# One context bank for two head groups: values of head pairs side by side, one copy, one transposition and one normalisation for both

## The chip, the cores and the metric

The kernel runs on the eight cores of one Trainium2 chip, as one program that each core executes on its own share of the inputs. The metric is device time in microseconds (us) of the slowest core. Each core has TensorE (PE; its weight loads are listed apart as PEld), VectorE (DVE), ScalarE (ACT), GpSimd (POOL) and SyncE (SP), which here issues the DMAs.

## The reference, cut to what matters

A layer norm, then a four-layer transformer encoder with 16 heads of 8 dimensions and a relative position term, beside a linear layer with a LoRA product; after that a second attention with 16 heads of 64 dimensions and a mixture of 8 experts. The change lies in the attention of the four-layer part:

```python
def _attn(xn, Wq, bq, Wk, bk, Wv, bv, Wo, bo, u):
    B, S, _ = xn.shape
    sh = lambda t: t.reshape(B, S, N_HEAD, HEAD_DIM).transpose(0, 2, 1, 3)
    q = sh(xn @ Wq.T + bq)
    k = sh(xn @ Wk.T + bk)
    v = sh(xn @ Wv.T + bv)
    ...
    p = jax.nn.softmax(scores, axis=-1)
    ctx = jnp.einsum('bhqk,bhkd->bhqd', p, v).transpose(0, 2, 1, 3).reshape(B, S, D_MODEL)
    return ctx @ Wo.T + bo
```

The input is 2 x 1024 x 128; attention is causal over 1024 tokens.

## The kernel before

A core holds all 1024 tokens of one batch element in the four-layer part. Tokens go in 4 chunks of 256 queries (`c`), heads in 4 groups of 4 (`g`); a unit `u` is one layer, chunk and group (64 units, `UNITS`), and chunk `c` has `2(c+1)` key tiles of 128, so the 16 units of a layer have 80 key tiles and the four layers 320. Scores are made twice. The steps of a unit, with the names that the program's plan gives them:

- **A** (lines 1083 to 1092): scores with queries on the partitions, into one of three shared PSUM banks (`bank`); DVE takes their maxima (`mxa`, `mxb`, line 1470). **MS**, **M**, **M2**: POOL splits the maxima in two bf16 parts, PE transposes them, DVE copies them (`nm`) and a DMA puts them under the queries.
- **B** (lines 1116, 1122): scores again, keys on the partitions, the maximum already subtracted; ACT takes the exponential (`prob`, line 916).
- **PV** (line 1142), one step per key tile: four matmuls, one per head of the group, stationary `vst` (8 value columns and a column of ones, f32), moving `prob` (256 or, in the last key tile, 128 queries). Each head has a strip of 32 columns of the array and writes 9 of 32 partitions of the one context bank `ctxb`. An f32 matmul has two instructions in the trace, so a PV step has 8, and 320 steps 2560. The array is in another tiling (four strips) in a PV than in everything around it. A run of PV steps with no other matmul between them is called a stretch below.
- **E** (ACT, line 924): copies `ctxb` to `osb`. The first PV of the next unit waits for it, since `ctxb` is single.
- **T** (PE, line 1151): two f32 transpositions of `osb` into a shared bank; then DVE takes the reciprocal of the ones column (`rz`, line 1494) and multiplies into `att` (line 1497).
- After the fourth group of a chunk: **X** (transposition of `att`, line 1158), **O** (output projection, line 1029), the MLP **F1**, **F2** (lines 1173, 1183), then norm and projections of the next layer.

The order in which each engine runs its steps is made ahead of time. A planner (`make_plan`, `in_order`) places steps with costs, head starts and urgencies in tables of numbers (`URGENCY`, `HEAD_START`, `BY_CHUNK`, `CHUNK0`, `LAYER0`, `LAYER3` and others); every engine then works its own steps strictly in that order, with semaphore waits. The start is SP's loads, a norm whose reciprocal root is on POOL (lines 816, 819), and the first projections; POOL sets constants before it (lines 792 to 807).

## Time and profile before

| | |
|---|---|
| median of 3 runs | 862.99 us (862.67 to 928.87) |
| the profiled execution, slowest core | 864.5 us |
| its span, first to last instruction (core 1) | 862.7 us |
| spans of the eight cores | 856.1 to 862.7 us |
| mean granted TensorE clock of the cores | 0.974 to 0.986 |
| busy: PE, PEld, DVE, ACT, POOL | 784.6, 517.2, 586.1, 501.7, 149.1 us |

The profiled execution's own time is 1.8 us over its span and 1.5 us over the median. The first PV starts at 72.3 us and the last at 707.8 us, so the stretch that the change touches is 72 to 709 us of the span. Matmuls are pipelined, and the end of one is modelled: the busy time of PE counts the run-out of a matmul as busy, so the distance from one start to the next is the better measure of what a matmul costs.

### The profile page before, as it was taken

The page shows a single profiled execution, that of the slowest core. Times are in us where ns is not written, and L with a number is a line of the kernel's source. Part 1 is how long each engine was busy: PE and PEld are TensorE (multiplying, and loading weights), DVE is VectorE, ACT ScalarE, POOL GpSimd, SP SyncE. Part 2 cuts the span into 40 slices and gives each one's busy share as a digit, 9 for nine tenths or more (in the row PEclk, how much of TensorE's full clock was granted, in tenths as well). Part 3 has the DMA queues.
Part 4 walks back from the last instruction along what each step waited for, and adds up shares of the span by engine and source line. Part 5 has one row for each costly group of instructions (what it writes and reads, how often), then busy time and mean ns, then how long its engine had stood idle before and what let it go on. Part 6 is the DMA issues. An engine that isn't in the chain of part 4 may idle for free.

```text
span 862.7 us, 18303 instructions; the slowest of 8 cores (856.1 to 862.7 us)
## 1 busy us (share of the span) xinstructions
PE 784.6 (91%) x7450; PEld 517.2 (60%) x7450; DVE 586.1 (68%) x1433; ACT 501.7 (58%) x730; POOL 149.1 (17%) x296
## 2 busy tenths in 40 slices
PE   3659999999998999999997999999999999888898
PEld 2426556567665565666665556666665667556577
DVE  4758777876687777777786777678788434367543
ACT  2105556666656757566665656667656774566652
POOL 4222122212113321121223212112201001000000
PEclk9968999999999999999999999999999999999999
DMA  4763322302011402020122210220300201000021
GB/s 117 178 151 101 91 73 65 84 2 79 8 50 39 129 9 76 11 76 2 50 84 55 83 31 18 69 100 2 83 2 2 82 1 43 15 1 1 1 56 38
DMA packets 34515, 46.57 MB, mean 54 GB/s; under 512 B 5850, under 2 KB 30320, under 8 KB 31472
## 3 DMA queue, kind: packets, MB, share of 16 engines
...
q14 instruction: 24, 0.20, 0.1%
...
## 4 chain that ended last, share of the span: by engine, by line
PE 70%; DVE 17%; ACT 6%; DMA 2%; issue 2%; POOL 1%; SPq 1%; DVEq 0%; POOLq 0%; ACTq 0%
PE ctxb L1142 13%; PE scores L1116 12%; PE bank L1083 10%; DVE mxb L1470 5%; PE bank L1183 4%; PE scores L1173 3%; DVE mxa L1470 3%; PE scores L1122 3%; PE bank L1092 3%; PE bank L1324 2%; ACT prob L916 2%; DVE xn L1395 2%; PE scores L1299 2%; PE bank L1151 2%; PE bank L1053 2%
## 5 line engine op out<-in xcount | busy, mean ns | idle before, releaser
L916 ACT ACTIVATE prob<-scores 128x1024 f32<-128x1024 f32 x320 | 289.6, 937 | 168.6 <-PE scores L1116 95.4
L1470 DVE TENSOR_REDUCE mxa<-bank 128x1 f32<-128x512 f32 (+3 forms) x352 | 208.6, 634 | 54.0 <-PE bank L1092 53.0
L1083 PE MATMUL bank<-kst,qst 96*128 96x512 bf16 (+1 forms) x640 | 193.4, 346 | 17.5 <-DMA kst<-scr 7.6
L1116 PE MATMUL scores<-qst,kst 98*128 98x256 bf16 (+1 forms) x1280 | 188.1, 263 | 0.7 <-ACT prob L916 0.6
L1470 DVE TENSOR_REDUCE mxb<-bank 128x1 f32<-128x512 f32 x256 | 164.5, 682 | 33.2 <-PE bank L1083 32.8
L1142 PE MATMUL ctxb<-prob,vst 128*9 128x256 f32 (+1 forms) x2560 | 152.4, 359 | 0.0
L1116 PEld LDWEIGHTS scores<-qst,kst 98*128 98x128 bf16 x1280 | 118.4, 98 | 36.0 <-issue 4.6
L1083 PEld LDWEIGHTS bank<-kst,qst 96*128 96x128 bf16 x640 | 60.9, 99 | 78.0 <-issue 23.8
L1092 PE MATMUL bank<-identb,bmask 128*128 128x128 bf16 x512 | 101.4, 226 | 0.0
L1142 PEld LDWEIGHTS ctxb<-prob,vst 128*9 128x9 f32 x2560 | 55.0, 90 | 69.7 <-issue 29.9
L1122 PE MATMUL scores<-bmask,identb 128*128 128x256 bf16 x256 | 67.7, 278 | 0.0
L816 POOL TENSOR_SCALAR vare<-mv 128x2 f32<-128x2 f32 x40 | 10.1, 252 | 271.5 <-DVE mv L1389 271.4
L1092 PEld LDWEIGHTS bank<-identb,bmask 128*128 128x128 bf16 x512 | 51.9, 101 | 5.7 <-issue 0.3
L1087 PE MATMUL bank<-kst,qst 96*128 96x128 bf16 x256 | 48.1, 226 | 7.0 <-DMA kst<-scr 6.4
L842 POOL TENSOR_SCALAR mxs<-mxa 128x8 bf16<-128x8 f32 x64 | 15.9, 248 | 164.3 <-DVE mxa L1477 106.5
L924 ACT ACTIVATE osb<-ctxb 128x256 f32<-128x256 f32 x64 | 24.6, 384 | 32.9 <-PE ctxb L1142 32.8
L1400 DVE TENSOR_TENSOR h<-bank,h 128x256 f32<-128x256 f32 x32 | 13.6, 424 | 35.0 <-PE bank L1183 26.6
L1183 PE MATMUL bank<-wall,hid 128*128 128x128 f32 x256 | 33.6, 287 | 1.4 <-DVE mxa L1470 0.8
L1022 PE MATMUL bank<-ident,xn 128*128 128x128 f32 x72 | 15.9, 304 | 20.9 <-DVE xn L1395 19.0
L1183 PEld LDWEIGHTS bank<-wall,hid 128*128 128x128 f32 x256 | 31.4, 200 | 4.2 <-issue 2.3
L1173 PE MATMUL scores<-x2t,wall 128*128 128x256 f32 x128 | 31.7, 390 | 1.9 <-ACT x2t L869 1.6
L1087 PEld LDWEIGHTS bank<-kst,qst 96*128 96x128 bf16 x256 | 25.7, 101 | 12.1 <-DMA kst<-scr 6.7
...
## 6 DMA issues: line engine op xcount, KB each, us to landing
...
```

Source lines behind the costliest of these rows:

```text
L916: act.activation(prob[:, e % PBUF, :, 0:w], scores[n % 2][:, :, 0:w], ACT.Exp, scale=SCALE0).then_inc(s("scores_free"), 1)
L924: act.activation(osb[:, u % 2, :], ctxb[:, 0:CW], ACT.Copy).then_inc(s("context_out"), 1)
L1053: mm = pe.matmul(b[:, x * CW:(x + 1) * CW], wall[:, l % 2, w:w + D], xt[:, k % 2, :], start=True, stop=True)
L1083: mm = pe.matmul(out[:, 0:whole].rearrange("p (j t) -> p j t", t=CW), queries, kst[0:KDOT, l % 2, k0 // CW:(k0 + whole) // CW, head, :], s ...
L1087: mm = pe.matmul(out[:, whole:w], queries, kst[0:KDOT, l % 2, (k0 + whole) // CW, head, 0:w - whole], start=True, stop=not diagonal)
L1092: mm = pe.matmul(out[:, w - P:w], bmask[:, :], identb[:, :], start=False, stop=True)
L1116: mm = pe.matmul(scores[n % 2][:, r, 0:w], kst[0:KMAX, l % 2, st // TPC, g * GH + r, st % TPC * P:(st % TPC + 1) * P], qst[0:KMAX, c, g * ...
L1122: mm = pe.matmul(scores[n % 2][:, r - 1:r + 1, 0:P], identb[:, :], bmask[:, :].unsqueeze(1).to_broadcast([P, 2, P]), start=False, stop=True)
L1142: mm = pe.matmul(ctxb[32 * r:32 * r + HD0 + 1, CW - w:CW], vst[:, l % 2, st, g * GH + r, :], prob[:, n % PBUF, r, 0:w], start=(st == 0), s ...
L1173: mm = pe.matmul(scores[n % 2][:, m, :], wall[:, k // NC % 2, W1 + m * P:W1 + (m + 1) * P], x2t[:, k % 2, :], start=True, stop=True)
L1183: mm = pe.matmul(b[:, x * P:(x + 1) * P], hid[:, m, x * P:(x + 1) * P], wall[:, k // NC % 2, W2 + m * P:W2 + (m + 1) * P], start=(m == 0), ...
L1470: ins = dve.tensor_reduce(out, bank_of(step)[:, 0:n * w].rearrange("p (h t) -> p h t", h=n), AX_X, ALU.max)
```

## The change

Two head groups, `g` even and the odd one after it, share `ctxb`. `vst` now holds, for each pair of heads, three slots of 9 columns: values and one of the even group's head, nine zeros, values and one of the odd group's head. A PV of the even group takes slots 0 and 1 as its stationary operand, a PV of the odd group slots 1 and 2: each is 18 columns wide, adds to its own 9 rows of `ctxb` and zeros to the other's. E and T exist for odd units alone, 32 of each in place of 64; DVE takes one reciprocal of 16 elements and two products of 64 for a pair, where it took two reciprocals of 8 and two products of 64. POOL sets the zeros at the start. The columns of `Wv`, `bv` and `Wo` are permuted on the way in. All waits on E and T are counted by pairs, `osb` changes sides every pair, and the tables of the planner have new numbers. The lines of the kernel after are numbered up to 20 higher.

```diff
...
-URGENCY = {'A': 1.42, 'B': 1.76, 'PV': 2.79, 'T': 2.87, 'E': 0.46, 'M': 4.1, 'M2': 1.07, 'S': 0.56, 'EX': 2.51, 'TP': 2.43, 'CV': 2.8, 'XA': 2.13, 'XT': 2.64, 'UP': 2.24, 'DN': 0.85, 'ROUTE': 1.58, 'WT': 1.97, 'Y': 0.82}
+URGENCY = {'A': 1.42, 'B': 1.89, 'PV': 2.79, 'T': 2.87, 'E': 0.46, 'M': 3.83, 'M2': 1.07, 'S': 0.56, 'EX': 2.51, 'TP': 2.54, 'CV': 2.67, 'XA': 2.91, 'XT': 2.64, 'UP': 2.24, 'DN': 0.95, 'ROUTE': 1.58, 'WT': 1.97, 'Y': 0.82}
...
-LAYER3 = {'A': 0.0, 'B': 0.0, 'PV': 0.0, 'M': 0.0, 'M2': 1.11, 'MS': 3.63, 'E': 0.0, 'T': 0.0, 'X': 0.0, 'O': 0.0, 'N2': 0.0, 'L2': 0.16, 'F1': 0.0, 'F2': 0.0, 'N1': 0.0, 'L1': 0.0, 'Q': 0.0, 'KV': 0.0, 'S1': 0.0, 'S2': 0.0, 'S2R': 0.0, 'SW': 0.0, 'SR': 0.0}
-LINGER = 0.01
...
+LAYER3 = {'A': 0.0, 'B': 0.0, 'PV': 0.24, 'M': 0.0, 'M2': 0.0, 'MS': 6.52, 'E': 0.0, 'T': -0.18, 'X': 0.0, 'O': 0.0, 'N2': 0.0, 'L2': 0.0, 'F1': 0.0, 'F2': 0.0, 'N1': 0.0, 'L1': 0.0, 'Q': 0.0, 'KV': 0.0, 'S1': 0.0, 'S2': 0.0, 'S2R': 0.0, 'SW': 0.0, 'SR': 0.0}
+LINGER = 0.03
...
-HOLD = 0.2
+HOLD = 0.16
...
-            deps += [("E", u - 1)] if st == 0 and u else []
+            deps += [("E", u - 1)] if st == 0 and u and not g % 2 else []
             pvs.append(("PV", u, st))
             step(pvs[-1], 1, [("PE", .43 if full else .22)], deps)
-        step(("E", u), 0, [("ACT", .38)], [pvs[-1]] + ([("T", u - 2)] if u >= 2 else []))
-        step(("T", u), 1, [("PE", .22), ("DVE", .3)], [("E", u)], "bank")
+        if g % 2:
+            step(("E", u), 0, [("ACT", .38)], [pvs[-1]] + ([("T", u - 4)] if u >= 4 else []))
+            step(("T", u), 1, [("PE", .22), ("DVE", .5)], [("E", u)], "bank")
...
-        vst = sb("vst", [P, 2, NT, H0, HD0 + 1])
+        vst = sb("vst", [P, 2, NT, PAIRS, 3, SLOT])
...
-        rz = sb("rz", [P, ABUF, TPC, GH])
+        rz = sb("rz", [P, 4, TPC, GH, 2])
...
-            pool.memset(vst[:, :, :, :, HD0:HD0 + 1].rearrange("p u t h o -> p (u t h) o"), 1.0)\
-                .then_inc(s("ones_set"), 1)
+            pairs = vst[:, :].rearrange("p u t h z d -> p (u t h) z d")
+            pool.memset(pairs[:, :, 0:3:2, HD0:HD0 + 1], 1.0).then_inc(s("ones_set"), 1)
+            pool.memset(pairs[:, :, 1, :], 0.0).then_inc(s("ones_set"), 1)
             pool.memset(wtp[:, :, 3 * KFULL:], 0.0).then_inc(s("ones_set"), 1)
             pool.memset(mxs[:, :, 2 * GH * TPC:], 0.0).then_inc(s("ones_set"), 1)
...
-                    if u >= 2:
-                        filled(act, ("T", u - 2))
-                    act.activation(osb[:, u % 2, :], ctxb[:, 0:CW], ACT.Copy).then_inc(s("context_out"), 1)
+                    if u >= 4:
+                        filled(act, ("T", u - 4))
+                    act.activation(osb[:, u // 2 % 2, :], ctxb[:, 0:CW], ACT.Copy).then_inc(s("context_out"), 1)
...
                     if st == 0:
-                        if u == 0:
+                        if u % 2:
+                            pass
+                        elif u == 0:
                             if fresh(pe, "context_zero", 1):
...
                         else:
-                            if fresh(pe, "context_out", u):
-                                pe.wait_ge(s("context_out"), u)
+                            if fresh(pe, "context_out", u // 2):
+                                pe.wait_ge(s("context_out"), u // 2)
                     if fresh(pe, "scores_free", STEP_B[("B", u, st)] + 1):
                         pe.wait_ge(s("scores_free"), STEP_B[("B", u, st)] + 1)
                     w = CW if st < keys_of(u) - 1 else P
                     for r in range(GH):
-                        mm = pe.matmul(ctxb[32 * r:32 * r + HD0 + 1, CW - w:CW], vst[:, l % 2, st, g * GH + r, :],
-                                       prob[:, n % PBUF, r, 0:w], start=(st == 0), stop=(st == keys_of(u) - 1))
+                        both = vst[:, l % 2, st, g // 2 * GH + r, g % 2:g % 2 + 2, :].rearrange("p z d -> p (z d)")
+                        mm = pe.matmul(ctxb[32 * r:32 * r + 2 * SLOT, CW - w:CW], both,
+                                       prob[:, n % PBUF, r, 0:w], start=(st == 0 and not g % 2),
+                                       stop=(st == keys_of(u) - 1 and g % 2 == 1))
                     mm.then_inc(s("context_done"), 1)
...
-                    if fresh(pe, "context_out", u + 1):
-                        pe.wait_ge(s("context_out"), u + 1)
+                    if fresh(pe, "context_out", u // 2 + 1):
+                        pe.wait_ge(s("context_out"), u // 2 + 1)
                     b = take_bank(pe, step)
                     for x in range(TPC):
-                        mm = pe.transpose(b[:, x * P:(x + 1) * P], osb[:, u % 2, x * P:(x + 1) * P], ident[:, :])
+                        mm = pe.transpose(b[:, x * P:(x + 1) * P], osb[:, u // 2 % 2, x * P:(x + 1) * P], ident[:, :])
...
-                        ins = dve.tensor_tensor(vst[:, l % 2, t, :, 0:HD0],
-                                                b[:, CW + x * P:CW + (x + 1) * P].rearrange("p (h d) -> p h d", d=HD0),
-                                                vb[:, l % 2, VB["bv"], :].rearrange("p (h d) -> p h d", d=HD0), ALU.add)
+                        ins = dve.tensor_tensor(vst[:, l % 2, t, :, 0:3:2, 0:HD0],
+                                                b[:, CW + x * P:CW + (x + 1) * P]
+                                                .rearrange("p (h e d) -> p h e d", h=PAIRS, e=2),
+                                                vb[:, l % 2, VB["bv"], :].rearrange("p (h e d) -> p h e d", h=PAIRS, e=2),
+                                                ALU.add)
...
-                    v = bank_of(step)[:, 0:TPC * P].rearrange("p (t h d) -> p t h d", t=TPC, h=GH)
-                    dve.reciprocal(rz[:, u % ABUF], v[:, :, :, HD0]).then_inc(s("rz_ready"), 1)
-                    if fresh(dve, "rz_ready", u + 1):
...
+                    v = bank_of(step)[:, 0:TPC * P].rearrange("p (t h d) -> p t h d", t=TPC, h=GH)[:, :, :, 0:2 * SLOT]\
+                        .rearrange("p t h (e d) -> p t h e d", e=2)
+                    z = rz[:, u // 2 % 4]
+                    dve.reciprocal(z, v[:, :, :, :, HD0]).then_inc(s("rz_ready"), 1)
+                    if fresh(dve, "rz_ready", u // 2 + 1):
+                        dve.wait_ge(s("rz_ready"), u // 2 + 1)
+                    out = att[:, k % 2, :, g // 2 * 2 * GH * HD0:(g // 2 + 1) * 2 * GH * HD0]\
+                        .rearrange("p t (h e d) -> p t h e d", h=GH, e=2)
+                    for x in range(TPC):
+                        ins = dve.tensor_tensor(out[:, x], v[:, x, :, :, 0:HD0],
+                                                z[:, x].unsqueeze(3).to_broadcast([P, GH, 2, HD0]), ALU.mult)
+                    ins.then_inc(free(step), 1)
...
+    paired = np.arange(D).reshape(NG // 2, 2, GH, HD0).transpose(0, 2, 1, 3).reshape(-1)
...
```

Three places show how the order moves. First TensorE in layer 3, chunk 0, groups 0 and 1: PV of unit (3, 0, 0), scores of later units, T of that unit, and further on the PV of group 1. Before:

```order
L1142 MATMUL ctxb<-prob,vst 9x256 x4
L1142 MATMUL ctxb<-prob,vst 9x128 x4
L1116 MATMUL scores<-qst,kst 128x256 x2
L1122 MATMUL scores<-bmask,identb 128x2x128
L1116 MATMUL scores<-qst,kst 128x256 x2
L1122 MATMUL scores<-bmask,identb 128x2x128
L1151 MATMUL bank<-ident,osb 128x128 x2
L1029 MATMUL bank<-wall,ctxt 128x128 x2
L1083 MATMUL bank<-kst,qst 128x512
L1092 MATMUL bank<-identb,bmask 128x128
```

After, the PV steps of both groups, one behind the other:

```order
L1154 MATMUL ctxb<-prob,vst 18x256 x4
L1154 MATMUL ctxb<-prob,vst 18x128 x4
L1154 MATMUL ctxb<-prob,vst 18x256 x4
L1154 MATMUL ctxb<-prob,vst 18x128 x4
L1125 MATMUL scores<-qst,kst 128x256 x2
L1131 MATMUL scores<-bmask,identb 128x2x128
L1125 MATMUL scores<-qst,kst 128x256 x2
L1131 MATMUL scores<-bmask,identb 128x2x128
```

The T behind the even group is gone and the four PV steps of two units are one stretch.

Second TensorE in layer 3, chunk 1, group 2: T of the group before, then the four PV steps (three of 256 queries, one of 128) at once. Before:

```order
L1151 MATMUL bank<-ident,osb 128x128 x2
L1142 MATMUL ctxb<-prob,vst 9x256 x12
L1142 MATMUL ctxb<-prob,vst 9x128 x4
L1083 MATMUL bank<-kst,qst 128x512
L1087 MATMUL bank<-kst,qst 128x128
```

After, the last three of the same four PV steps:

```order
L1154 MATMUL ctxb<-prob,vst 18x256 x4
L1111 MATMUL bank<-identb,mxs 128x128
L1092 MATMUL bank<-kst,qst 128x512 x2
L1125 MATMUL scores<-qst,kst 128x128 x2
L1131 MATMUL scores<-bmask,identb 128x2x128
L1125 MATMUL scores<-qst,kst 128x128 x2
L1131 MATMUL scores<-bmask,identb 128x2x128
L1154 MATMUL ctxb<-prob,vst 18x256 x4
L1125 MATMUL scores<-qst,kst 128x256 x4
L1154 MATMUL ctxb<-prob,vst 18x128 x4
```

The steps that were one stretch are four, with scores (B, A) and an M between them. Over the whole order the stretches of PV number 147 before (layers 0 to 3: 40, 35, 39, 33) and 165 after (33, 34, 36, 62).

Third POOL at the start, where the constants are set ahead of the first norm. Before:

```order
L802 AFFINE_SELECT bmask<-bmask 128x128
L804 MEMSET vst 128x256
L806 MEMSET wtp 128x2x101
L807 MEMSET mxs 128x8x112
L816 TENSOR_SCALAR vare<-mv 128x2
L819 TENSOR_TENSOR rstd<-vare,half 128x2
```

After:

```order
L810 AFFINE_SELECT bmask<-bmask 128x128
L813 MEMSET vst 128x128x2
L814 MEMSET vst 128x128x9
L815 MEMSET wtp 128x2x101
L816 MEMSET mxs 128x8x112
L825 TENSOR_SCALAR vare<-mv 128x2
L828 TENSOR_TENSOR rstd<-vare,half 128x2
```

One more memset, 128 partitions x 1152 elements, stands in front of the norm's first POOL instruction.

## Rows read from the trace of the kernel before

**Rows 1.** The page: busy time of engines, and the chain that ended last.

```profile
PE 784.6 (91%) x7450; PEld 517.2 (60%) x7450; DVE 586.1 (68%) x1433; ACT 501.7 (58%) x730; POOL 149.1 (17%) x296
...
PE 70%; DVE 17%; ACT 6%; DMA 2%; issue 2%; POOL 1%; SPq 1%; DVEq 0%; POOLq 0%; ACTq 0%
```

**Rows 2.** Busy time by stretch (start and layers): us, PE, PEld, DVE, ACT, POOL, clock, DMA.

```profile
0.00:72.00 72.00, 40.08 (x203) 27.15 (x204) 42.49 (x117) 12.76 (x19) 20.86 (x48) 0.86 0.59 145
72.00:228.00 156.00, 148.93 (x1552) 94.61 (x1549) 117.23 (x275) 98.60 (x130) 33.44 (x63) 1.00 0.24 64
228.00:386.00 158.00, 149.20 (x1524) 96.78 (x1525) 120.47 (x282) 100.38 (x134) 35.54 (x66) 1.00 0.19 53
386.00:545.00 159.00, 149.35 (x1494) 97.19 (x1493) 117.36 (x280) 99.72 (x133) 35.64 (x66) 0.99 0.16 46
545.00:709.00 164.00, 159.44 (x1657) 101.71 (x1655) 111.38 (x263) 110.40 (x148) 21.02 (x48) 1.00 0.14 43
```

**Rows 3.** Groups of instructions by form, PE: busy us, mean ns, idle before.

```profile
L1142 PE MATMUL ctxb<-prob,vst 128*9 128x256 f32 x2048 | 135.8, 380 | 0.0
...
L1151 PE MATMUL bank<-ident,osb 128*128 128x128 f32 x128 | 26.7, 290 | 5.6 <-ACT osb L924 4.1 <-DVE mxa L1470 0.5 <-DVE nm L1487 0.3
```

**Rows 4.** Timeline around two T steps: start, length, what.

```profile
398.60 0.22 PE L1092 MATMUL bank<-identb,bmask 128*128 128x128 bf16 x1
399.01 0.44 PE L1151 MATMUL bank<-ident,osb 128*128 128x128 f32 x2 [0.18 <-ACT osb L924]
399.28 0.22 PE L1116 MATMUL scores<-qst,kst 98*128 98x128 bf16 x1
...
411.26 0.38 PE L1151 MATMUL bank<-ident,osb 128*128 128x128 f32 x2
411.48 0.38 PE L1083 MATMUL bank<-kst,qst 96*128 96x512 bf16 x1
```

**Rows 5.** Who waited for whom, 72 to 709 us: total us, times, longest.

```profile
PE bank L1151 <- ACT osb L924: 4.1, 12, 0.8
...
PEld ctxb L1142 <- issue: 29.9, 123, 0.8
...
PEld bank L1151 <- ACT osb L924: 13.2, 34, 1.0
...
PEld ctxb L1142 <- ACT prob L916: 4.5, 19, 0.4
```

**Rows 6.** Timeline of PE around a stretch of one PV step, and a stretch of four.

```profile
395.86 0.22 PE L1092 MATMUL bank<-identb,bmask 128*128 128x128 bf16 x1
...
396.01 0.62 PE L1142 MATMUL ctxb<-prob,vst 128*9 128x256 f32 x8
...
396.56 0.28 PE L1083 MATMUL bank<-kst,qst 96*128 96x256 bf16 x1
...
654.14 1.92 PE L1142 MATMUL ctxb<-prob,vst 128*9 128x256 f32 x32
```

**Rows 7.** Weight loads by form: busy us, mean ns, idle before.

```profile
L1142 PEld LDWEIGHTS ctxb<-prob,vst 128*9 128x9 f32 x2560 | 55.0, 90 | 69.7 <-issue 29.9 <-ACT prob L916 4.5
...
L1183 PEld LDWEIGHTS bank<-wall,hid 128*128 128x128 f32 x256 | 31.4, 200 | 4.2 <-issue 2.3 <-ACT prob L916 1.3 <-ACT hid L941 0.5
```

**Rows 8.** Groups by form on DVE and ACT: busy us, mean ns, idle before.

```profile
L1497 DVE TENSOR_TENSOR att<-bank,rz 128x64 f32<-128x64 f32 x64 | 14.4, 224 | 2.2
...
L1494 DVE RECIPROCAL rz<-bank 128x8 f32<-128x8 f32 x64 | 12.8, 199 | 12.0 <-PE bank L1151 11.7
...
L924 ACT ACTIVATE osb<-ctxb 128x256 f32<-128x256 f32 x64 | 24.6, 384 | 32.9 <-PE ctxb L1142 32.8
```

**Rows 9.** Timeline of the start: the last constants on POOL and the first norm.

```profile
2.23 0.55 POOL L804 MEMSET vst<- 128x256 f32 x1
...
2.89 0.84 POOL L807 MEMSET mxs<- 128x896 bf16 x1
...
3.51 0.25 DVE L1389 BATCH_NORM_AGGREGATE mv<-stats 128x2 f32<-128x6 f32 x2
3.93 0.23 POOL L816 TENSOR_SCALAR vare<-mv 128x2 f32<-128x2 f32 x1 [0.20 <-DVE mv L1389]
```

More of the change, by code:

```diff
@@ L88, in keys_of @@
     return (UNITS[u][1] + 1) * TPC
+SLOT = HD0 + 1
+PAIRS = H0 // 2
 def split_engine(k):
@@ new lines @@
+BY_CHUNK = {'A': [0, 0, 0, 0], 'B': [0.01, 0, 0, 0], 'PV': [-0.21, 0, 0, 0.09], 'M': [0, 0, -0.11, 0], 'T': [0, 0, 0, 0], 'Q': [-0.0, 0.25, 0.39, 0.47], 'N1': [0.13, 0, 0.21, 0], 'F1': [-0.19, 0.01, 0, 0], 'O': [0, 0.09, 0, 0]}
+CHUNK0 = {'A': 0.0, 'B': -0.08, 'PV': 0.0, 'M': 0.0, 'M2': 0.0, 'MS': 0.0, 'E': 0.0, 'T': 0.0, 'X': 0.0, 'O': 0.0, 'N2': 5.12, 'L2': 0.01, 'F1': 0.0, 'F2': 0.0, 'N1': 0.0, 'L1': 0.0, 'Q': 0.0, 'KV': 0.0, 'S1': 0.0, 'S2': -0.01, 'S2R': 0.0, 'SW': -0.16, 'SR': 0.0}
+LAYER0 = {'A': 0.0, 'B': 0.0, 'PV': -0.02, 'M': 0.0, 'M2': 0.0, 'MS': 0.0, 'E': 0.0, 'T': 0.0, 'X': 1.85, 'O': 0.0, 'N2': 0.0, 'L2': 0.0, 'F1': -0.6, 'F2': 0.0, 'N1': 0.0, 'L1': 0.0, 'Q': 0.36, 'KV': 0.0, 'S1': 0.98, 'S2': 0.0, 'S2R': 0.0, 'SW': 0.0, 'SR': -1.4}
@@ L122 @@
+LAYER3 = {'A': 0.0, 'B': 0.0, 'PV': 0.24, 'M': 0.0, 'M2': 0.0, 'MS': 6.52, 'E': 0.0, 'T': -0.18, 'X': 0.0, 'O': 0.0, 'N2': 0.0, 'L2': 0.0, 'F1': 0.0, 'F2': 0.0, 'N1': 0.0, 'L1': 0.0, 'Q': 0.0, 'KV': 0.0, 'S1': 0.0, 'S2': 0.0, 'S2R': 0.0, 'SW': 0.0, 'SR': 0.0}
+LINGER = 0.03
+STACK_IN = 5.0
 ROW_IN = 1.92
-HOLD = 0.2
+HOLD = 0.16
 ENDED = 0.6
@@ L317, in make_plan @@
     for i in range(3):
-        step(("LW", i), 4, [("PE", mm(128)), ("DVE", .2)], [("LW", i - 1) if i else ("T", 2 * NG), ("LOAD", 0)], "bank")
+        step(("LW", i), 4, [("PE", mm(128)), ("DVE", .2)], [("LW", i - 1) if i else ("T", 2 * NG + 1), ("LOAD", 0)], "bank")
     for c in range(NC):
@@ L323, in make_plan @@
     end = ("PV", len(UNITS) - 1, NT - 1)
-    step(("RAW",), 4, [("DGE", .6)], [("T", 3 * NC * NG)])
+    step(("RAW",), 4, [("DGE", .6)], [("T", 3 * NC * NG + 1)])
     step(("L2W",), 4, [("DGE", 3.0)], [end])
@@ L487, in build @@
         v1 = f32_flat(qst[:, :], "c h t").bitcast(F32).rearrange("p (t d) -> p t d", t=NT)
-        q1 = f32_flat(vst[:, :], "u t h d")[:, 0:NP1 * CW].rearrange("p (n t) -> p n t", n=NP1)
+        q1 = f32_flat(vst[:, :], "u t h z d")[:, 0:NP1 * CW].rearrange("p (n t) -> p n t", n=NP1)
         prob_flat = f32_flat(prob[:, :], "u h t")
@@ L1096, in _ @@
                     if u == 0:
-                        if fresh(pe, "ones_set", 3):
-                            pe.wait_ge(s("ones_set"), 3)
+                        if fresh(pe, "ones_set", 4):
+                            pe.wait_ge(s("ones_set"), 4)
                     if fresh(pe, "max_parts", 2 * (MSTEP[("MS", u)] + 1)):
@@ L1492, in _ @@
                     filled(dve, step)
-                    v = bank_of(step)[:, 0:TPC * P].rearrange("p (t h d) -> p t h d", t=TPC, h=GH)
-                    dve.reciprocal(rz[:, u % ABUF], v[:, :, :, HD0]).then_inc(s("rz_ready"), 1)
-                    if fresh(dve, "rz_ready", u + 1):
-                        dve.wait_ge(s("rz_ready"), u + 1)
-                    dve.tensor_tensor(
-                        att[:, k % 2, :, g * GH * HD0:(g + 1) * GH * HD0].rearrange("p t (h d) -> p t h d", h=GH),
-                        v[:, :, :, 0:HD0], rz[:, u % ABUF].unsqueeze(3).to_broadcast([P, TPC, GH, HD0]),
-                        ALU.mult).then_inc(free(step), 1)
+                    v = bank_of(step)[:, 0:TPC * P].rearrange("p (t h d) -> p t h d", t=TPC, h=GH)[:, :, :, 0:2 * SLOT]\
[10 more added lines that the diff above has]
+                    ins.then_inc(free(step), 1)
                 if kind == "O":
@@ L1716 @@
     shared = {
-        "wall": np.concatenate([wq[:, :, by_place], wq[:, :, swapped], wk[:, :, by_place], turned("Wv"), turned("Wo"), turned("W1"), w2], 2),
+        "wall": np.concatenate([wq[:, :, by_place], wq[:, :, swapped], wk[:, :, by_place], turned("Wv")[:, :, paired],
+                                turned("Wo")[:, paired], turned("W1"), w2], 2),
         "vc": np.stack(rows, 2),
-        "vb": np.broadcast_to(np.stack([a["L0_attn_" + n] for n in ("bv", "bo", "b2")], 1)[:, None],
+        "vb": np.broadcast_to(np.stack([a["L0_attn_bv"][:, paired], a["L0_attn_bo"], a["L0_attn_b2"]], 1)[:, None],
                               (LAYERS, P, 3, D)),
```

10 lines of the change are left out of this document (3 added, 7 removed).

## The prediction

> **What bounds the kernel now.** I read the page first: PE is busy 91% of the span, DVE 68%, ACT 58%, and the chain that ended last is 70% PE, 17% DVE, 6% ACT [rows 1]. Then the stretches: from 72 us on the clock is full (2.4 GHz), PE is busy 149 of each 156 to 159 us in layers 0 to 2 and 159.4 of 164 in layer 3, while DVE and ACT have a quarter to a third free [rows 2]. So TensorE's own stream of steps sets the pace, and work taken off it is worth its slot; layer 3 is tighter than the others. That PE is not always fed shows in the waits: its T steps wait for the copy of the context bank [rows 3 to 5]. The first 72 us are a different matter: PE is busy 40 of 72 us and the DMAs 59% [rows 2].
>
> **The change, part by part.**
>
> (1) *32 of 64 T steps leave PE.* A T has two transpositions. Where nothing holds it, the next matmul starts 11.48 - 11.26 = 0.22 us after it [rows 4]. 32 x 0.22 = 7.0 us, all on PE's stream in a phase where PE has hardly a gap: -7.0.
>
> (2) *The waits of those T steps.* At 398.60 a matmul of 128 columns starts; it streams about 0.06 us, yet the T starts only at 399.01, since it waits for E [rows 4]: a hole of 0.35 us. Over all 64 T the idle time of PE before them by this releaser is 4.1 us, 0.06 each, which is too low since a run-out counts as busy; that of the weight loads is 13.2 us, 0.21 each, which is an upper end, since a load that comes behind a long matmul sits idle anyway [rows 5]. Halving the number of T takes away 32 x 0.06 = 2.0 to 32 x 0.21 = 6.6 us. I take 5, near the upper end, as the hole that I could measure by starts was wider than 0.21. The remaining T wait as before: they too follow an E at once. -5.
>
> (3) *Changes of tiling.* PV alone uses strips of 32 columns. The matmul before a stretch starts at 395.86 and would be through its 0.06 at 395.92, the PV starts at 396.01: 0.09 us. A stretch of one step lasts 0.62 us and one of four 1.92, so a step more costs (1.92 - 0.62) / 3 = 0.43 us; the stretch of one that starts at 396.01 would be through at 396.44, but the next matmul starts at 396.56: 0.12 us. So each stretch costs 0.21 us beside its work [rows 6], and the 29.9 us in 123 places, 0.24 each, that loads of PV waited for nothing shown [rows 5] fit it. The order has 18 stretches more: 11 fewer in layers 0 to 2 and 29 more in layer 3. 18 x 0.21 = +3.8, of which layer 3 alone pays 29 x 0.21 = 6.1.
>
> (4) *18 stationary columns in place of 9.* The matmul itself streams the same 256 or 128 columns of `prob`. Its weight load takes 90 ns for 9 columns in f32, and an f32 load of 128 columns 200 ns [rows 7]. (200 - 90) / 119 = 0.92 ns a column, so nine more are 8.3 ns a load. Eight loads stand in a step of 0.43 us, and loads of PV are idle 69.7 us against 55.0 busy [rows 7], so they lie beside the four matmuls that run. Only the first loads of a stretch, with nothing running behind them, are exposed: at most 4 x 8.3 = 33 ns in 165 stretches, 5 us; at least nothing, as a strip can begin once its own load is through. I take +1, near the lower end, because PE and the loads start together at 396.01 in the same place. If every load were exposed it would be 2560 x 8.3 ns = 21 us; that is a rival below. The Trainium skill, "TensorE: Matmul & The Clock Gate", section "LDWEIGHTS (loading the stationary operand)", gives a load (its columns / 1.2) ns; by it nine columns more would be an estimated 7.5 ns, and the sum with all loads exposed some 2 us lower. The rows agree with the slope but show a fixed part of about 80 ns on top of it.
>
> (5) *DVE.* A pair cost 2 x (199 + 224) = 846 ns, now one reciprocal of 16 and two products of 64, 199 + 2 x 224 = 647 ns [rows 8]: 32 x 0.2 = 6.4 us less on DVE, and 32 fewer uses of the three shared banks. DVE holds 17% of the chain [rows 1], so about 1 us of it is on the path: between 0 and -6.4, I take -1. Behind the last T of a chunk X waits for the products, and this T's normalisation is 0.22 us longer; 16 such places, at most +3.5 us, mostly covered by the A steps that are queued there: counted in the bound. The split of `vst` writes on DVE stays two products of 128; nothing.
>
> (6) *ACT.* 32 copies of 384 ns, 12.3 us, go [rows 8]. ACT idles in front of its copies and holds 6% of the chain; PV waits for `prob` 4.5 us in all [rows 5]. Between 0 and -2, I take -0.5.
>
> (7) *The first PV of an odd group no longer waits for E.* Before PV no wait for a copy shows at all, PE idle is 0.0 [rows 3]: the order had put other work in between. So no wait goes, only freedom of order comes; it is what lets 11 unit boundaries lie inside a stretch, counted in (3).
>
> (8) *Start.* POOL ends its last memset at 2.89 + 0.84 = 3.73 us, and the norm's first POOL instruction starts at 3.93, after `mv` at 3.76 [rows 9]: there is about 0.1 us of slack. The new memset writes 1152 elements a partition. Rows of before give 0.84 us / 896 = 0.94 ns and 0.55 / 256 = 2.1 ns an element: 1.1 to 2.5 us. I take 1.3, near the contiguous one as its runs are nine elements, less the slack +1.2. The start then waits for transfers (DMA busy 59%), which could swallow it, so the lower end is 0. SP's loads of the first 60 us are re-ordered too (positions of chunk 1 before its splits, the dense weights before its stack reads), but the same bytes stand ahead of the last read of chunk 1: nothing, with 2 us either way.
>
> Sum: -7.0 - 5 + 3.8 + 1 - 1 - 0.5 + 1.2 = -7.5 us. From the profiled execution 864.5 - 7.5 = 857.0; that run lies 1.5 us over the median of the runs, so the prediction is 863.0 - 7.5 = **855.5 us**, 0.9% faster.
>
> **Rivals.** *A: more comes back than counted.* The re-made order could also close holes that belong to no single step. Terms at their far ends: (1) -7.0, (2) -6.6, (3) +3.8, (4) 0, (5) -6.4, (6) -2, (8) 0: -18.2, 844.8 us. For it: DVE holds 17% of the chain. Against: layer 3's PE is 97% busy already, and its stretches nearly double.
>
> *B: the order gives the gain back.* The 29 further stretches of layer 3 are single PV steps, each put right behind an exponential. If each also waits for `prob` as the 19 places do, 4.5 / 19 = 0.24 us [rows 5], that is 29 x 0.24 = +7.0; (2) at its lower end gives +3: -7.5 + 10 = +2.5, 865.5; with half of it 860.5. I put B at 862. It speaks for it that single steps leave no slack between exponential and PV.
>
> *C, slower than before: the wider loads are exposed.* All 2560 loads, 8.3 ns each, +21 in place of +1: 863.0 - 7.5 + 20 = 875.5 us. The point from which the change loses is 8.5 us over 2560 loads, 3.3 ns exposed per load. Against it: loads of PV are idle more than half of a stretch. [...] The Trainium skill, in the section named above, would make this 874 by 7.5 ns a load.
>
> *D: the change does nothing visible*, because PE's freed slots were gaps anyway: -7.0 and -5 vanish, +5 stays, 868 us. Against: the stream in layers 0 to 3 is 91 to 97% busy.
>
> **How the numbers follow.** The forecast (850 to 860) has 0.5, A 0.15, B 0.22, C 0.06, D 0.07. The range reaches from 844 to 868; it leaves out C (0.06), some of A (0.05) and some of D and B (0.06). A measurement of this kernel can tell about 2% from no change, 17 us. Faster by over 2% (below 845.7) is two thirds of A, 0.10, as its other terms will hardly all stand at their ends, and 0.02 for what I don't see: 0.12. Slower by over 2% (above 880.3) would be C with B on top: 0.03. The rest, 0.85, is within.
>
> **What the profile after would show.** (1) 64 transpositions of `osb`, 32 copies, 32 reciprocals of 16 elements. (2) Weight loads of T idle for the copy about 6 to 7 us in all, not 13.2. (3) "issue" before PV loads about 165/147 of 29.9, 33 us; layers 0 to 2 shorter by some 4 us each ((24 x 0.38 + 11 x 0.21) / 3 = 3.8, with 0.22 + 0.16 for a T), layer 3 longer by about 3 us (6.1 - 8 x 0.38). (4) Loads of 18 columns at about 98 ns and a PV step still 0.43 us; a step of 0.45 or more would be C. (8) The second memset of `vst` 1.1 to 2.5 us long and the first norm late by that. The prediction is wrong if the first exponential or the first PV comes more than 3 us late or early, or if PV waits for `prob` grow by more than 5 us.

## The result: 10 us faster, and the profile after

| | before | after |
|---|---|---|
| median of 6 runs, same chip | 863.73 us (862.67 to 928.87) | 853.77 us (852.97 to 952.68) |
| ratio, 95% interval | | 0.9884 [0.9867, 0.9901] |
| the profiled execution, and the span of its slowest core | 864.5, 862.7 us | 852.97, 851.2 us |
| spans of the eight cores | 856.1 to 862.7 us | 845.6 to 851.2 us |

The slowest executions of either kernel had a lower granted clock on one die and are left out of the ratio. The ratio is 1.2% under one, 10.0 us: a gain clear of the noise, though under 2%. The median lies 1.7 us from the forecast of 855.5 and inside its range. The page of the changed kernel, the lines that answer to [rows 1]:

```profile
PE 777.6 (91%) x7386; PEld 509.5 (60%) x7386; DVE 577.6 (68%) x1401; ACT 487.8 (57%) x696; POOL 150.4 (18%) x297
...
PE 74%; DVE 15%; ACT 5%; issue 3%; POOL 2%; DVEq 0%; POOLq 0%; ACTq 0%
```

The counts are what the change says: 64 matmuls and loads fewer on PE, 32 instructions fewer on DVE. ACT has 34 records fewer for 32 copies. PE is 91% busy as before: the span shrank with its work. The same windows as in [rows 2] (stretch, then busy us and count of PE, PEld, DVE, ACT, POOL, then granted clock, DMA share, GB/s):

```profile
0.00:72.00 72.00, 42.04 (x253) 26.97 (x253) 46.68 (x123) 13.96 (x20) 22.32 (x51) 0.76 0.61 151
72.00:228.00 156.00, 148.57 (x1570) 98.19 (x1567) 116.95 (x277) 98.15 (x128) 35.05 (x66) 1.00 0.23 61
228.00:386.00 158.00, 150.82 (x1536) 99.63 (x1537) 116.92 (x274) 100.67 (x130) 35.00 (x63) 0.99 0.19 54
386.00:545.00 159.00, 150.77 (x1550) 97.08 (x1543) 117.50 (x273) 99.70 (x129) 36.05 (x68) 1.00 0.20 53
545.00:709.00 164.00, 158.72 (x1508) 94.79 (x1506) 107.20 (x252) 103.08 (x137) 21.09 (x47) 1.00 0.11 36
```

In the first 72 us PE has 253 instructions where it had 203, at a mean granted clock of 0.76 for 0.86: the program is ahead already at 72 us. The starts of the first and the last PV (the two times behind the durations) are 72.3 and 707.8 us before. After:

```profile
L1154 PE MATMUL ctxb<-prob,vst x2560: 272/379/393, 66.4 to 699.0; 128*18 128x256 f32 x159, 128*18 128x128 f32 x38
```

The exponentials, before:

```profile
L916 ACT ACTIVATE prob<-scores x320: 578/1024/1049, 64.7 to 705.2; 128x1024 f32<-128x1024 f32 x160
```

And after:

```profile
L925 ACT ACTIVATE prob<-scores x320: 587/1024/1042, 61.1 to 698.1; 128x1024 f32<-128x1024 f32 x160
```

The first PV comes at 66.4 us where it came at 72.3, the first exponential at 61.1 for 64.7. The core that is profiled before started late among its eight: on the mean of eight cores the first PV moves from 68.4 to 64.6 us, 3.8 earlier, and the first exponential from 61.2 to 59.6, 1.7 earlier. To see where each layer ends, the PV matmuls are counted up: a layer has 80 PV steps of 8, so 640, 1280, 1920 and 2560 mark the end of PV in each layer. Windows from 0 on of PV alone, before (the first window, in steps of 1 us, that holds the count):

```profile
0.00:227.00 227.00, 38.85 (x640) 0.95 0.35 90
0.00:392.00 392.00, 76.54 (x1280) 0.97 0.28 74
0.00:560.00 560.00, 115.06 (x1920) 0.98 0.25 67
0.00:708.00 708.00, 152.30 (x2560) 0.98 0.22 61
```

And after:

```profile
0.00:217.00 217.00, 37.80 (x640) 0.92 0.37 94
0.00:381.00 381.00, 75.60 (x1280) 0.95 0.29 76
0.00:544.00 544.00, 113.89 (x1920) 0.97 0.26 69
0.00:700.00 700.00, 157.89 (x2560) 0.97 0.23 62
```

After is ahead by 10, 11, 16 and then 8 us on these two cores, and layer 3 takes 156 us, from 544 to 700, where it took 148. The mean of eight cores, which parts the start from layer 0, gives 3.8 us for all ahead of the first PV, then 3.8, 1.9 and 4.4 us less in layers 0, 1 and 2, and 7.1 us more in layer 3. The forms that answer to [rows 3], [rows 7] and [rows 8] (busy us, mean ns of one, idle before):

```profile
L1154 PE MATMUL ctxb<-prob,vst 128*18 128x256 f32 x2048 | 141.5, 383 | 1.2 <-ACT prob L925 1.2
L1154 PEld LDWEIGHTS ctxb<-prob,vst 128*18 128x18 f32 x2560 | 57.1, 97 | 72.9 <-issue 26.8 <-ACT prob L925 18.8
...
L1164 PE MATMUL bank<-ident,osb 128*128 128x128 f32 x64 | 12.8, 282 | 1.3 <-ACT osb L933 0.5 <-DVE mxb L1485 0.3
L933 ACT ACTIVATE osb<-ctxb 128x256 f32<-128x256 f32 x32 | 12.3, 383 | 11.4 <-PE ctxb L1154 11.4
L1517 DVE TENSOR_TENSOR att<-bank,rz 128x64 f32<-128x64 f32 x64 | 11.3, 218 | 1.1
L1511 DVE RECIPROCAL rz<-bank 128x16 f32<-128x16 f32 x32 | 7.9, 246 | 8.2 <-PE bank L1164 8.1
```

Half the transpositions, half the copies and half the reciprocals. A load of 18 columns takes 97 ns for 90, the reciprocal of 16 takes 246 ns for the 199 of 8, each product as long as before. The waits of the weight loads from 60 to 700 us, answering to [rows 5] (us in total, times, longest; the first T of the program starts at 74.6 us):

```profile
PEld ctxb L1154 <- issue: 26.8, 105, 0.8
...
PEld ctxb L1154 <- ACT prob L925: 18.8, 57, 0.8
PEld bank L1031 <- DVE xn L1408: 13.4, 18, 1.7
...
PEld bank L1171 <- DVE att L1517: 9.5, 15, 1.5
...
PEld bank L1164 <- ACT osb L933: 4.0, 10, 0.6
```

T waits 4.0 us for E instead of 13.2. But PV waits for its exponential in 57 places, 18.8 us, where it was 19 places and 4.5 us. A stretch of four PV steps, answering to [rows 6]:

```profile
199.91 1.92 PE L1154 MATMUL ctxb<-prob,vst 128*18 128x256 f32 x32
201.77 0.28 PE L1092 MATMUL bank<-kst,qst 96*128 96x256 bf16 x1
```

It lasts 1.92 us, the same as with 9 columns. The start on POOL, answering to [rows 9]:

```profile
2.22 0.54 POOL L813 MEMSET vst<- 128x256 f32 x1
2.61 1.17 POOL L814 MEMSET vst<- 128x1152 f32 x1
...
3.92 0.84 POOL L816 MEMSET mxs<- 128x896 bf16 x1
4.74 0.23 POOL L825 TENSOR_SCALAR vare<-mv 128x2 f32<-128x2 f32 x1
```

The norm's first POOL instruction comes at 4.74 us, 0.81 later than before.

### The profile page after: what moved, and what is told of

Read it like the earlier page. It is cut to its first block, busy times and chain, and to the rows that moved or that the text cites. A ratio compares the mean times of both kernels' runs of the same rounds, so it can differ in the third digit from the quotient of the medians.

```text
span 851.2 us, 18037 instructions; the slowest of 8 cores (845.6 to 851.2 us)
## 1 busy us (share of the span) xinstructions
PE 777.6 (91%) x7386; PEld 509.5 (60%) x7386; DVE 577.6 (68%) x1401; ACT 487.8 (57%) x696; POOL 150.4 (18%) x297
## 4 chain that ended last, share of the span: by engine, by line
PE 74%; DVE 15%; ACT 5%; issue 3%; POOL 2%; DVEq 0%; POOLq 0%; ACTq 0%
PE ctxb L1154 15%; PE scores L1125 13%; PE bank L1092 11%; DVE mxb L1485 4%; PE bank L1196 4%; PE scores L1186 3%; DVE mxa L1485 3%; PE scores L1131 3%; PE bank L1101 3%; PE bank L1337 3%; PE bank L1062 2%; PE scores L1312 2%; PE bank L1243 2%; PE bank L1031 1%; PE bank L1096 1%
## 5 line engine op out<-in xcount | busy, mean ns | idle before, releaser
L1154 PE MATMUL ctxb<-prob,vst 128*18 128x256 f32 (+1 forms) x2560 | 157.9, 361 | 1.7 <-ACT prob L925 1.6
L1092 PEld LDWEIGHTS bank<-kst,qst 96*128 96x128 bf16 x640 | 60.6, 98 | 77.3 <-issue 26.6
L1154 PEld LDWEIGHTS ctxb<-prob,vst 128*18 128x18 f32 x2560 | 57.1, 97 | 72.9 <-issue 26.8
L836 POOL TENSOR_TENSOR h<-h,vb 128x256 f32<-128x256 f32 x32 | 23.2, 725 | 50.2 <-DVE xn L1408 35.7
L1031 PEld LDWEIGHTS bank<-ident,xn 128*128 128x128 f32 x72 | 7.9, 146 | 39.0 <-DVE xn L1408 27.6
```

The lines of the kernel that those rows point to most:

```text
L1031: mm = pe.transpose(b[:, x * P:(x + 1) * P], src[:, t, :], ident[:, :])
L1092: mm = pe.matmul(out[:, 0:whole].rearrange("p (j t) -> p j t", t=CW), queries, kst[0:KDOT, l % 2, k0 // CW:(k0 + whole) // CW, head, :], s ...
L1154: mm = pe.matmul(ctxb[32 * r:32 * r + 2 * SLOT, CW - w:CW], both, prob[:, n % PBUF, r, 0:w], start=(st == 0 and not g % 2), stop=(st == ke ...
```

## The experiments

The diff mixes four things: the shared bank itself, the order re-made with other numbers (with 18 stretches of PV more), another sequence of SP's loads at the start, and the memset. The first ones hold all but one of them still; those that change the tables move more than one. Differences between two kernels are taken from their ratios to the kernel before, times 863.7 us. A second measure is used beside them: the starts of M's first transposition and of the last PV, averaged over the eight cores of each profile, which cut the program in start, middle and tail (after the last PV).

| kernel | median | ratio to before | start, middle, tail |
|---|---|---|---|
| before | 863.73 | 1 | 57.2, 646.0, 155.0 |
| after | 853.77 | 0.9884 [0.9867, 0.9901] | 55.5, 641.0, 152.1 |
| same_order | 859.26 | 0.9952 [0.9934, 0.9970] | 58.9, 640.5, 155.9 |
| new_tables | 867.08 | 1.0042 [1.0029, 1.0055] | 54.5, 654.7, 152.0 |
| wide | 863.61 | 1.0001 [0.9988, 1.0013] | 58.9, 646.5, 154.9 |
| late_zeros | 851.97 | 0.9872 [0.9856, 0.9888] | 55.2, 642.4, 152.2 |
| double_t | 863.72 | 1.0003 [0.9989, 1.0017] | 58.0, 645.4, 155.3 |
| split | 867.37 | 1.0049 [1.0031, 1.0067] | 57.8, 651.4, 155.0 |
| sp_old | 857.62 | 0.9924 [0.9902, 0.9946] | 59.7, 641.5, 152.3 |
| before_sp | 859.29 | 0.9952 [0.9937, 0.9967] | 54.5, 645.7, 154.7 |
| old_tables | 898.12 | 1.0314 [1.0183, 1.0445] | 57.9, 664.7, 164.5 |
| old_tables_again | 898.29 | 1.0397 [1.0379, 1.0416] | 57.8, 664.7, 163.9 |
| l3_old | 869.97 | none | 55.2, 643.0, 164.0 |
| l3_pv0 | 850.12 | 0.9839 [0.9822, 0.9855] | 54.9, 634.5, 154.8 |

**same_order: the shared bank in the order of before.**

```diff
 (all tables and make_plan as before)
-PLAN = make_plan()
+PLAN = [x for x in make_plan() if not (x[0] in ("E", "T") and x[1] % 2 == 0)]
```

> The kernel after (pair-wide values, one E, T and normalisation for a pair) with its steps in the order of the kernel before, from which only the 32 E and 32 T of even groups are struck out; stretches of PV stay 147, SP's order stays that of before. Theory 1, the prediction's: the T slots and the holes in front of them carry the gain. Then this kernel gains at least what the kernel after does: -7.0 (slots) -5 (holes) -1.5 (DVE, ACT) +0.8 (late first norm) +1 (loads) = -11.7, 852 us. Theory 2: the gain of the kernel after comes from its re-made order (start and end), and the struck-out steps were covered: 860 us or more.

Measured 0.9952, 4.1 us less than before, 5.9 us short of after. So under half of the gain belongs to the shared bank alone. The middle is 5.5 us shorter; the start lies between 57.2 and 59.7 us in the runs that share SP's old sequence. Its waits of weight loads, 60 to 700 us:

```profile
PEld bank L1030 <- DVE xn L1407: 14.4, 20, 1.5
...
PEld bank L1170 <- DVE att L1516: 9.0, 15, 0.9
PEld bank L1163 <- ACT osb L932: 6.8, 19, 0.9
```

**wide: 18 stationary columns and the zeros alone**, in the kernel before: 64 T, one group in the bank at a time.

```diff
-    pe.matmul(ctxb[32*r:32*r+9], vst[:, l % 2, st, g * GH + r, :], prob...)
+    pe.matmul(ctxb[32*r:32*r+18], vst[..., g // 2 * GH + r, g % 2:g % 2 + 2, :], prob...)
```

> The kernel before, in its own order and with all 64 E and T, but with the stationary operand of PV 18 columns wide (values of a head pair with zeros between) and the zeros set at the start. Theory 1: only the late norm (+0.8) and the first loads of 147 stretches (0 to 33 ns each, taken as +1): 865.5 us, and between 864.5 and 869. Rival C of the prediction: every load exposed, 2560 x 8 ns = +20, 884 us.

Measured 1.0001, within 0.13% of nothing, about 1 us either way. Its waits in the same window, for the comparison with same_order:

```profile
PEld bank L1157 <- ACT osb L929: 12.9, 33, 1.0
PEld bank L1027 <- DVE xn L1401: 12.6, 18, 1.5
...
PEld bank L1164 <- DVE att L1508: 6.6, 14, 0.7
```

The wider loads and the late norm cost nothing that can be measured, and rival C (+20 us) is refuted. The pair also shows what became of the waits for E. In same_order they are 12.9 - 6.8 = 6.1 us less, while X waits 2.4 us more for `att` and the transpositions behind a norm 1.8 us more for `xn`. Some rows fell too, so the sum counts: over all releasers, on the mean of eight cores, the weight loads are idle 154.1 us from 60 to 700 us in wide and 156.7 in same_order. The 6.1 us are all back under other names, in a window in which same_order is some 6 us further on at its end.

**double_t: the 32 T steps of same_order with each transposition done twice**, so that PE has the old number of transpositions again.

```diff
-    for x in range(TPC):
+    for x in (*range(TPC), *range(TPC)):
```

> The kernel of the run same_order (859.3 us), in which each of the 32 remaining T steps does its two transpositions twice into the same bank, so that PE streams as many f32 transpositions as before the change, with no further wait for a copy. It prices the slots by themselves. Theory 1 (slots lie wholly on PE's path): 32 x 0.22 = +7.0, 866 us, as slow as before or slower. Theory 2 (PE's freed slots were half covered): +3 us or less, 862.

Measured 1.0003: 4.4 us over same_order (2.0 us either way), 0.14 us for each of 32. That is the whole gain of same_order. Against the kernel before double_t lies at 0.3 us, 1.2 either way, so nothing that can be measured is left over for holes, copies or DVE. In the timeline of PE the slot itself is longer than 0.14. In double_t:

```profile
312.52 0.66 PE L1163 MATMUL bank<-ident,osb 128*128 128x128 f32 x4
313.01 0.38 PE L1091 MATMUL bank<-kst,qst 96*128 96x512 bf16 x1
```

At the same place in same_order:

```profile
312.33 0.44 PE L1163 MATMUL bank<-ident,osb 128*128 128x128 f32 x2
312.61 0.38 PE L1091 MATMUL bank<-kst,qst 96*128 96x512 bf16 x1
```

Four transpositions take 0.49 us from start to start, two take 0.28 at this place, so two more cost 0.21. In all but two of the 32 places the next matmul moves by about that much. So the third of 7.0 us that does not reach the time is not lost at the T itself but taken up further on: on the mean of eight cores the weight loads are idle 151.9 us from 60 to 700 us, 4.8 less than in same_order. How large that third is stays rough, as 4.4 us has 2.0 either way.

**split: more stretches with the same steps.** In same_order the last PV of a stretch is moved behind the next scores step wherever that is free: 209 stretches for 147.

```diff
+        if z[0] in ("A", "B") and seen == "PV" and not (z[0] == "B" and n_b[z] >= n_pv[s] + PBUF):
...
+                    plan.insert(j, plan.pop(i))
```

> The kernel of the run same_order, in which the last PV step of a stretch is moved behind the next score step of PE where buffers allow it: 209 stretches in place of 147, the same work and otherwise the same order. It prices a change of tiling. Prediction's price: 62 x 0.21 = +13 us, 872 us. Rival: a stretch more costs nothing beside its work, since PE waits elsewhere: +2 us or less, 861.

Measured 1.0049: 8.4 us over same_order (2.2 either way), all of it in the middle (651.4 for 640.5), 0.13 us for each of 62 stretches. The weight loads of PV wait for nothing shown in 165 places, 39.0 us, where in same_order it is 122 places and 29.3 us.

**sp_old and before_sp: SP's loads at the start.** The first 25 steps of SP in after are put in the sequence of before, and the reverse.

```diff
 PLAN = make_plan()
+START = [...]
+AT = [i for i, x in enumerate(PLAN) if x in START]
+for i, x in zip(AT, START):
+    PLAN[i] = x
```

> The kernel after, in which SP's first 25 steps (loads of inputs, positions, splits to and from scratch) stand in the sequence of the kernel before; all other engines keep their order. Theory A: the order of the loads gives the earlier start; the start returns to that of same_order, +3.4 us, 857 us. Theory B: PE's earlier projections of chunk 2 give it, and the time stays 853.8.

> The kernel before, unchanged but for SP's first 25 steps, which stand in the sequence of the kernel after. If the earlier start is the order of the loads and nothing of the shared bank (run sp_old: 3.8 us), this kernel gains it alone: 863.8 - 3.8 = 860 us. Rival: the order helps only behind the later first norm, and this stays at 863.8.

sp_old 0.9924, so the sequence is worth 3.5 us in after (2.4 either way); before_sp 0.9952, so alone and without any shared bank it is worth 4.1 us (1.3 either way). The start moves by 4.2 us (59.7 to 55.5) and 2.7 us (57.2 to 54.5), the middle by 0.5 or less. SP's queue in the kernel before (start, length, what):

```profile
33.05 4.86 SPq L681 DMA_DIRECT2D kst<-in_pos  x4
...
39.74 0.75 SPq L681 DMA_DIRECT2D kst<-scr  x1
```

And after:

```profile
27.09 2.60 SPq L689 DMA_DIRECT2D kst<-in_pos  x4
...
38.12 0.74 SPq L689 DMA_DIRECT2D kst<-scr  x1
```

The four loads of positions take 4.86 us to issue where they stand between the writes of chunk 1's splits and the last of their reads back, and 2.60 us where they stand ahead of both. The last read of `kst` for chunk 1 goes out 1.6 us earlier. On PE, the A that waits for it, in the kernel before:

```profile
50.47 0.40 PE L1083 MATMUL bank<-kst,qst 96*128 96x256 bf16 x1 [7.65 <-DMA kst<-scr]
```

In after with SP's old sequence (sp_old):

```profile
49.98 0.39 PE L1096 MATMUL bank<-kst,qst 96*128 96x256 bf16 x1 [6.96 <-DMA kst<-scr]
```

In after:

```profile
46.85 0.39 PE L1092 MATMUL bank<-kst,qst 96*128 96x256 bf16 x1 [3.78 <-DMA kst<-scr]
```

And in the kernel before with SP's new sequence (before_sp):

```profile
44.50 0.39 PE L1087 MATMUL bank<-kst,qst 96*128 96x256 bf16 x1 [2.15 <-DMA kst<-scr]
```

The sequence alone takes this A from 50 us to 45 or 47, and its wait from 7.65 or 6.96 us to 2.15 or 3.78, with or without the shared bank. More than the 1.6 us of issue is gained; where the rest comes from was not followed.

**late_zeros: the memset of the zeros moved behind chunk 1's bias row on POOL.**

```diff
-            pool.memset(pairs[:, :, 1, :], 0.0).then_inc(s("ones_set"), 1)
...
+                    if step[1] == 1:
+                        pool.memset(pairs[:, :, 1, :], 0.0).then_inc(s("ones_set"), 1)
```

> The kernel after, with the memset of the zeros moved on POOL from ahead of the first norm to behind the bias row of chunk 1, where POOL waits for DVE. Theory 1: the norm starts 0.81 us earlier as in the trace of before, and the time falls by up to 0.8 us, to 853.0. Rival: the transfers of the start set the first score matmul, and nothing changes: 853.8 us.

Measured 0.9872 beside 0.9884; the intervals overlap. Whether the 0.8 us at the start is worth anything stays open; it is at most some 3 us.

**l3_pv0: one number of the tables.** The layer 3 urgency of PV is what cuts its stretches: with 0 for 0.24 the planner makes 138 stretches, 35 of them in layer 3, for 165 and 62.

```diff
-LAYER3 = {..., 'PV': 0.24, ...}
+LAYER3 = {..., 'PV': 0.0, ...}
```

> The kernel after with one number changed: the head start of 0.24 that PV has in layer 3 is 0. 138 stretches (35 in layer 3), 15 VP and 12 KP behind the last PV as in the kernel before. By 0.13 us a stretch 27 fewer are -3.5; three VP steps more in the tail are +2.9 there and at most as much off the middle: 850 to 853 us. Rival as for l3_old: 856 or more.

Measured 0.9839, the fastest of all: 850.12 us, 3.9 us under after (2.0 either way) for 27 stretches fewer, 0.14 each. PV counted up as above, the ends of layers 2 and 3:

```profile
0.00:543.00 543.00, 113.63 (x1920) 0.97 0.26 69
0.00:692.00 692.00, 152.31 (x2560) 0.98 0.23 62
```

Up to 543 us it is after's course; then layer 3 takes 149 us for 156. Three VP steps (value projections of the second attention) that after had ahead of the last PV are in the tail again, which is 2.7 us longer; that leaves about 4. So the shorter tail of after is moved work, not time gained. And the waits for the exponentials, weight loads, 60 to 700 us:

```profile
PEld ctxb L1154 <- issue: 30.3, 117, 0.4
...
PEld ctxb L1154 <- ACT prob L925: 5.5, 21, 0.4
```

18.8 us are 5.5 again. So in after most of the waits for `prob` came from the single PV steps of layer 3, as rival B said (15.6 of the 18.8 us lie behind 544 us). But a stretch costs 0.14 us here with that wait in it, and 0.13 us in split, where PV waits 3.1 us for `prob` in all. So what the 13.3 us of waits add to the time can't be told from nothing; B gave them 0.24 us each beside 0.21 for the stretch.

**new_tables: the kernel before with the planner's numbers of after.**

```diff
-URGENCY = {'A': 1.42, 'B': 1.76, 'PV': 2.79, ...}
+URGENCY = {'A': 1.42, 'B': 1.89, 'PV': 2.79, ...}
 ...
```

> The kernel before with nothing but the numbers of the planner's tables replaced by those of the kernel after (158 stretches of PV, of them 57 in layer 3; SP's loads at the start in the order of the kernel after). Theory 1: 11 more stretches cost 11 x 0.21 = 2.3 us, the earlier start seen in the trace gives 2.4 back: 864 us, no change. Theory 2, the order carries the gain: 855 to 858 us.

Measured 1.0042, 3.6 us slower than before, although its start and tail are 2.7 and 3.0 us shorter: the middle is 8.7 us longer. It has SP's new sequence, the same three VP steps moved from the tail into the middle, and 11 stretches more, 1.4 us by the price of split. The new numbers bring nothing by themselves. That they suit a stream without the even E and T is argued, from after alone.

**old_tables, old_tables_again and l3_old: the shared bank with the planner's numbers of before**, all of them, and those of `LAYER3` alone.

```diff
-LAYER3 = {..., 'M2': 0.0, 'MS': 6.52, ..., 'T': -0.18, ...}
+LAYER3 = {..., 'M2': 1.11, 'MS': 3.63, ..., 'T': 0.0, ...}
```

> The kernel after with all of the planner's tables as in the kernel before, so that the changed steps are planned afresh with the old numbers (146 stretches, old order of SP's loads at the start). Theory A: fresh planning is what the order's gain needs; start +3.4 against after, end as after or better (9 KP and 12 VP behind the last PV), so 856 us. Theory B: the new numbers carry it; then 859 to 862 us, as same_order.

> The kernel of the run old_tables once more, since all its executions there had a lower granted clock than its neighbours. Fresh planning with the old numbers: start +3.8 against after, 19 stretches fewer -2.5: 855 us. If it lies at 880 or more again, the plan itself is at fault.

> The kernel after with the planner's numbers for the last layer (LAYER3) as before: 131 stretches of PV in place of 165 (29 in place of 62 in layer 3), 9 VP and 8 KP left behind the last PV in place of 12 and 12. By the price that the run split gives, 8.1 / 62 = 0.13 us a stretch, 34 fewer are -4.4: 849 us. Rival: the single PV steps of layer 3 buy the end of the layer, and without them the time is 856 or more.

old_tables is 3 to 4% slower on both tries, and l3_old came out between 856.13 and 872.73 us, with no ratio. Both show a lower granted clock late in the program. l3_old on core 5, 750 to 800 us, columns as above:

```profile
750.00:800.00 50.00, 47.78 (x364) 30.88 (x362) 28.27 (x82) 27.14 (x60) 0.00 (x0) 0.81 0.00 1
```

On its core 0 the same window:

```profile
750.00:800.00 50.00, 45.30 (x404) 29.72 (x400) 31.11 (x96) 31.11 (x70) 0.00 (x0) 1.00 0.00 1
```

Six of eight cores stood at 0.79 to 0.81 from 750 us to the end, with spans of 864 to 867 us; core 1 was back at 1.00 from 750 us on and took 855.3. Core 0 took 848.2 us, and after's core 0 took 848.7, but the cores of after alone lie between 845.6 and 851.2. So l3_old shows nothing about 29 stretches in layer 3 in place of 62: its expectation of 849 us was not met and not refuted either, as the clock fell and three VP and four KP steps (key projections) moved ahead of the last PV besides. old_tables is 18.7 us longer than before already in the middle. Its order is not that of same_order: the planner, given 32 E and T fewer, places everything else anew. Which of its waits are the cause was not followed, and why the clock fell late in these kernels alone is open.

## Why the prediction held, and where its steps did not

| step | forecast | measured |
|---|---|---|
| (1) T slots | -7.0 | -4.4, 2.0 either way (double_t) |
| (2) holes before T, (5) DVE, (6) ACT | -6.5 | same_order leaves 0 beside (1), 1.2 either way |
| (4) wider loads | +1 | 0, 1 us either way (wide) |
| (3) 18 stretches more | +3.8 | +2.4 (split: 18 x 0.13) |
| rest of the new order | 0 | about -4.9 |
| (8) memset and late norm | +1.2 | within wide's 1 us |
| (8) SP's sequence | 0, 2 either way | -3.5 (sp_old), -4.1 (before_sp) |
| sum | -7.5 | -10.0 |

The measured total adds up by the ratios: -4.1 for same_order, -2.4 from there to sp_old, -3.5 from there to after. The step of -2.4 has 2.5 us either way, so it could be nothing; as it holds the +2.4 of the stretches, some -4.9 are left for the rest of the order. No run takes that rest apart, and what in the order brings it is open. The total came out 2.5 us from the forecast because two errors had opposite signs: the shared bank was put at about 12.5 us and brought 4.1, while the start and the rest of the order were put at next to nothing and brought about 8. That the time agrees is luck.

By two signs of its own the prediction was wrong. It gave the first PV 3 us either way: it came 3.8 us early on the mean of eight cores and 5.9 on the profiled ones. And it gave the waits of PV for `prob` 5 us of growth: they grew by 14.3.

**(1) was mis-sized.** The duration was right: 0.22 us is the slot. That all of it counts was wrong. PE is 94 to 97% busy in these layers [rows 2] (the prediction says 91 to 97 in rival D), yet time that is freed at a T can be waited away at a later step. Two thirds of 32 x 0.22 is what double_t gives.

**(2) failed in its effect.** The waits for E fell as forecast, from 12.9 us in wide to 6.8 in an order otherwise unchanged (4.0 in after; the forecast was 6 to 7). They were then to be gone. In same_order all of it is back at other loads, about half of it in waits for `xn`, `att`, `mxa` and `mxb`, which DVE makes. I read that as PE arriving earlier at data whose chain runs over DVE (it holds 15% of the chain that ended last after, 17% before); no run makes DVE faster to show it. A wait that one removed step shows is an upper bound; what it is worth depends on the next data that the same engine needs.

**(3) held in its mechanism, and its price was too high.** More stretches cost time: 0.13 us each, shown twice (split upwards, l3_pv0 downwards), not 0.21. The 0.12 us read behind a stretch of one and the 0.09 before it are there in the timeline [rows 6], but a part of the places lies in front of a wait. Between matmuls of the full array no such gap shows. In the kernel before, ahead of the matmul at 395.86 of [rows 6]:

```profile
395.80 0.22 PE L1087 MATMUL bank<-kst,qst 96*128 96x128 bf16 x1
```

From 395.80 to 395.86 is the 0.06 us that 128 columns stream. That the cause is the tiling is argued from this: no run has PV in the tiling of its neighbours, and that the first loads of a stretch are not made ahead of it would give such a gap too. In the Trainium skill, "TensorEngine Tiling (Array Packing)", section "Key Properties", a change of tiling mode drains TensorE; the 8.4 us of split agree with that, and the price of 0.13 us is this kernel's. The profile's sign, "issue" before PV loads at 33 us, missed: 26.8 us in 105 places, while 57 places now wait for `prob`. By layers the forecast was 3.8 us less in each of 0 to 2 and 3 us more in layer 3; on the mean of eight cores it was 3.8, 1.9 and 4.4 less and 7.1 more, and of the 7.1 some 2.7 are the three VP steps that the new order took out of the tail.

**(4) held, near its lower end.** 97 ns for 98 forecast, the PV step still 0.43 us (a stretch of one lasts 0.63 us: (1.92 - 0.63) / 3), and wide shows no cost. Rival C is out.

**(5)** X waits longer for `att`, 6.6 to 9.0 us, as the bound of (5) allowed, and the reciprocal of 16 took 47 ns more than was assumed. **(6)** nothing that can be told from zero. **(7)** nothing visible, as forecast.

**(8) half held.** Memset 1.17 us and norm 0.81 us late: as forecast. That SP's new sequence was worth nothing failed. I argued that the same bytes stand ahead of chunk 1's last read; it is the place among them that counts. The loads of positions hold SP for 4.86 us where they stood, and the trace of before had a wait of PE of 7.65 us for that very read. The prediction did not use it; it was the row from which to cost this edit.

Of the rivals, B is half shown. The single PV steps of layer 3 do wait for their exponentials, but the 3.9 us that l3_pv0 gains are what 27 stretches cost by split alone (27 x 0.13 = 3.5), and nothing is left of the 7 us that B gave the waits. So growing waits for `prob` were a poor sign for the total. A's time was not reached, although l3_pv0 with 850.1 us comes half way. D is out as it stands, since same_order is below 1 by more than its interval, but it had a part right: of the 12 us of (1) and (2) about 4 were there.
